# Vision tower, one core: the dense pixel buffer laid out by pairs of patches, all its copies on ScalarE, and extra patch matmuls in the draining iterations

## The chip, the core and the metric

The kernel runs on one core of a Trainium2 chip, as one program with one launch. The metric is the device time of the execution in microseconds (us). Below, PE is TensorE, DVE is VectorE, ACT is ScalarE, POOL is GpSimd and SP is SyncE; PEld is PE's weight load.

## The reference

Everything is in float32. The input `x` is 64 images of 3 x 224 x 224. Each image is cut into 8 x 8 patches of 28 x 28 pixels in 3 colours, and every patch, as a vector of 3 x 28 x 28 values, is multiplied by `W` (128 rows):

```python
patches = X.reshape(B, C, 8, 28, 8, 28).transpose(0, 2, 4, 1, 3, 5).reshape(B, 64, IN_D)
tokens = einsum('bpi,hi->bph', patches, W) + b
tokens = concatenate([cls, tokens], axis=1) * pos_embed
```

The 65 tokens of an image go through a layer norm and a slice attention (8 heads, 32 slice tokens a head, softmax over slices), with a residual; then through a second layer norm and an ordinary attention of 8 heads of 16 with its norm; last through a mixture of 8 experts (128 to 512 to 128, exact gelu), of which each token takes the one with the largest gate logit, and a last norm. The output is 64 x 65 x 128.

## The kernel before, in words

Four images make a group (`GI` = 4, 256 patches, 260 tokens), so there are `G` = 16 groups. The work on a group is a pipeline of eight stages. Body `i` (0 to 22, written out, one after the other in each engine's program) runs the patch products of group `i`, the slice attention of groups `i-1` to `i-3` (A1 to A3) and the second attention, its norm and the routing of groups `i-4` to `i-7` (F1 to F4). Bodies 0 to 15 have patch products. Bodies 16 to 22 only drain the pipeline. After them `pe_tail`, `act_tail`, `dve_tail` and `pool_tail` do the experts, in 40 tiles of 128 tokens.

A body has eight slots, 0 to 7. The order of the work in a slot is written by hand in the `body` function of each engine, and the engines meet only through semaphores. In each slot a unit of four heads of one image passes through the second attention: scores (L913), their maximum and difference on DVE (L1429, L1432), exp on ACT (L1230), transposes on PE (L922), copy to `eT` on ACT, contexts (L933), then a reciprocal and product on DVE into `cx` (L1539, L1544). The unit of slot `s` has its scores there and its transposes and contexts in the next slot. The normed rows `x_ring` of slot 0 (L1411) need `rs_f` from POOL.

Pixels are loaded by SP (`load_pixels`, L461) into one of two halves of `arena`, group by group: the row of a pixel in its patch, of one colour, is the partition (32 c + y), and along the partition lie 256 patches with 28 columns each. PE needs, for each column, the 256 patches side by side. So the pixels are copied into `xd`. The 28 columns are split into 21 (`STEPS`) and 7 (`TAIL`): matmul `s` takes column `s` of the three colours on partitions 0 to 95, and on partitions 96 to 123 one of the 7 last columns of colour `s // 7`. So 21 accumulating matmuls (L902, `patch_products`) of 124 rows by 256 columns make a group's patch products in `ps_t`. Each is recorded as two instructions.

`T_SLOT` = 2, 2, 2, 3, 3, 3, 3, 3 is how many of the 21 run in each slot, `T_FIRST` how many of these run before the transposes of the slot, the others at its end. DVE writes the columns of partitions 0 to 95 slot by slot (`pixel_columns`, L1574 to L1582), each time after PE's products of the group before that read them (`s_pt`). ACT writes the tails (`pixel_tail`, L1185) in slots 4 and 6 for the next group and in slot 0 for the present one. For group 0 ACT does all copies ahead of body 0. DVE reads `ps_t` in slot 7 into `hT` (L1440). `load_pixels` of group `g` waits until the copies of group `g-2` are done. SP stores `h_rows` (L733) once a body, behind the pixel load.

## Time and profile before

| | us |
|---|---|
| median of 3 runs | 1091.77 (1088.0 to 1094.27) |
| the profiled execution, its own time | 1087.78 |
| its span, first to last instruction | 1085.6 |

| engine | busy us | share of the span |
|---|---|---|
| PE | 926.6 | 85% |
| PEld | 800.8 | 74% |
| DVE | 730.7 | 67% |
| ACT | 568.1 | 52% |
| POOL | 394.1 | 36% |

The mean granted clock of PE is 0.831 of its full 2.4 GHz. Busy time is the time with an instruction in the engine. PE's matmuls are pipelined and their ends are modelled, so neighbouring records can overlap. In the lists, "idle before, releaser" is the time that an engine stood still just ahead of an instruction, and whose event ended most of it. A share of the span says little about one stage; what a stage waits for is read in its own stretch of the timeline.

### The profile page before, as it was taken

The page shows a single profiled execution, that of the slowest core. Times are in us where ns is not written, and L with a number is a line of the kernel's source. Part 1 is how long each engine was busy: PE and PEld are TensorE (multiplying, and loading weights), DVE is VectorE, ACT ScalarE, POOL GpSimd, SP SyncE. Part 2 cuts the span into 40 slices and gives each one's busy share as a digit, 9 for nine tenths or more (in the row PEclk, how much of TensorE's full clock was granted, in tenths as well). Part 3 has the DMA queues.
Part 4 walks back from the last instruction along what each step waited for, and adds up shares of the span by engine and source line. Part 5 has one row for each costly group of instructions (what it writes and reads, how often), then busy time and mean ns, then how long its engine had stood idle before and what let it go on. Part 6 is the DMA issues. An engine that isn't in the chain of part 4 may idle for free.

```text
span 1085.6 us, 19938 instructions
## 1 busy us (share of the span) xinstructions
PE 926.6 (85%) x6474; PEld 800.8 (74%) x6475; DVE 730.7 (67%) x2358; ACT 568.1 (52%) x1019; POOL 394.1 (36%) x495
## 2 busy tenths in 40 slices
PE   2678988999898989899999989898999888659881
PEld 1567877878787878778787878787797777558771
DVE  7286585685969696878787787859655565446662
ACT  1856466464746565655646464644424232148770
POOL 6010011222324242332424242524323344539995
PEclk9788869888988989898989898989858665569996
DMA  7784422404040312313040400000000050024334
GB/s 174 188 176 90 90 56 44 90 6 90 6 90 21 80 45 56 70 40 84 19 90 11 90 11 1 12 1 12 9 3 11 1 186 6 8 55 54 52 47 98
DMA packets 75761, 61.65 MB, mean 57 GB/s; under 512 B 8120, under 2 KB 72348, under 8 KB 75484
## 3 DMA queue, kind: packets, MB, share of 16 engines
q1 hardware_dynamic: 64684, 54.58, 21.5%
q0 software_dynamic: 7808, 4.83, 3.4%
q10 hardware_dynamic: 3184, 1.14, 0.6%
q8 instruction: 49, 0.80, 0.3%
q14 instruction: 36, 0.29, 0.1%
HBM read 51.45 MB, written 11.75 MB: 58 GB/s over the span
## 4 chain that ended last, share of the span: by engine, by line
PE 47%; DVE 22%; issue 12%; POOL 8%; SPq 5%; DMA 2%; ACT 2%; POOLq 0%; DVEq 0%; ACTq 0%
PE ps_t L902 7%; PE ps_a L946 5%; DVE xd L1582 4%; PE ps_s L913 4%; PE ps_e L933 4%; PE ps_a L963 4%; POOL rs_m L532 3%; PE ps_a L1060 3%; PE ps_a L977 3%; PE ps_a L1042 2%; PE ps_e L922 2%; DVE bd L1533 2%; SPq L474 2%; PE ps_a L1016 2%; PE ps_f L970 2%
## 5 line engine op out<-in xcount | busy, mean ns | idle before, releaser
L902 PE MATMUL ps_t<-xd,w_tok 124*128 124x256 f32 x672 | 210.2, 436 | 16.3 <-ACT xd L1194 16.3
L1194 ACT ACTIVATE xd<-arena 28x1792 f32<-28x1792 f32 (+2 forms) x56 | 178.2, 3193 | 13.1 <-DMA arena<-in_x 12.3
L1582 DVE COPY xd<-arena 96x512 f32<-96x512 f32 (+1 forms) x120 | 143.3, 1200 | 28.6 <-DMA arena<-in_x 25.1
L902 PEld LDWEIGHTS ps_t<-xd,w_tok 124*128 124x128 f32 x672 | 133.8, 216 | 37.2 <-issue 11.2
L1194 ACT ACTIVATE eT<-ps_e 65x260 f32<-65x260 f32 x128 | 49.1, 383 | 212.5 <-PE ps_e L922 211.0
L1539 DVE RECIPROCAL rcx<-ps_e 65x4 f32<-65x4 f32 x128 | 22.4, 175 | 155.1 <-PE ps_e L933 154.3
L810 POOL TENSOR_TENSOR km<-kT,head_mask 128x260 f32<-128x260 f32 x128 | 81.3, 641 | 124.8 <-PE ps_s L913 124.7
L913 PE MATMUL ps_s<-km,qT 128*65 128x260 f32 x256 | 97.7, 469 | 12.5 <-DVE e L1432 10.3
L922 PEld LDWEIGHTS ps_e<-ident,e 65*65 65x65 f32 x512 | 60.3, 173 | 60.0 <-issue 52.9
L933 PE MATMUL ps_e<-va,eT 65*65 65x17 f32 x1024 | 94.5, 228 | 10.1 <-ACT eT L1194 9.9
L933 PEld LDWEIGHTS ps_e<-va,eT 65*65 65x65 f32 x1024 | 87.5, 165 | 18.4 <-ACT eT L1194 14.6
L802 POOL TENSOR_TENSOR rs_f<-ve_f,mhalf 65x4 f32<-65x4 f32 x32 | 32.7, 1021 | 184.5 <-DVE ve_f L1401 184.4
L866 POOL TENSOR_TENSOR w<-w,mx 65x512 f32<-65x512 f32 x32 | 33.5, 1047 | 162.5 <-DVE mx L1590 158.0
L922 PE MATMUL ps_e<-ident,e 65*65 65x65 f32 x512 | 64.0, 260 | 28.5 <-DVE cx L1544 27.4
L946 PE MATMUL ps_a<-wT,osb 128*128 128x65 f32 x512 | 84.5, 319 | 0.6 <-DVE osb L1561 0.6
L946 PEld LDWEIGHTS ps_a<-wT,osb 128*128 128x128 f32 x512 | 81.3, 238 | 1.7 <-DVE osb L1561 0.8
L1230 ACT ACTIVATE e<-e 65x260 f32<-65x260 f32 x128 | 53.0, 414 | 47.2 <-DVE e L1432 45.7
L1429 DVE TENSOR_REDUCE mx<-ps_s 65x4 f32<-65x260 f32 x128 | 53.5, 418 | 28.2 <-PE ps_s L913 27.9
L527 POOL DMA_INDIRECT h_rows<-osb,idx x40 | 65.3, 1632 | 9.7 <-issue 9.5
L857 POOL DMA_INDIRECT rows_by_expert<-ts,pos_i x64 | 60.5, 945 | 18.4 <-issue 17.9
L1194 ACT ACTIVATE gn<-ps_a 128x1024 f32<-128x1024 f32 (+1 forms) x32 | 32.7, 1021 | 53.0 <-PE ps_a L1042 35.9
L1432 DVE TENSOR_TENSOR e<-ps_s,mx 65x260 f32<-65x260 f32 x128 | 54.3, 424 | 4.4
(244 smaller groups left out, 2003.2 us busy)
## 6 DMA issues: line engine op xcount, KB each, us to landing
arena<-in_x SPq DMA_DIRECT2D x192, 196.0 KB
osb<-rows_by_expert SPq DMA_DIRECT2D x40, 66.0 KB, 1.9
h_rows<-h SPq DMA_DIRECT2D x16, 130.0 KB
out<-h_rows SPq DMA_DIRECT2D x1, 2080.0 KB, 8.8
arena<-in_L_ffn_W SPq DMA_DIRECT2D x1, 2048.0 KB, 9.7
arena<-in_L_tok_W SPq DMA_DIRECT2D x1, 1176.0 KB, 6.0
h_rows<-hT_all SPq DMA_DIRECT2D x2, 512.0 KB
rows_by_expert<-ts,pos_i POOLq DMA_INDIRECT x64, 2.2
```

Of the source, the lines that this page charges most:

```text
L527: pool.indirect_dma_start(h_dram, bass.IndirectOffsetOnAxis(ap=idx[:, d:d + 1], axis=0), zb[:, d, :], None, compute_op=ALU.add).then_inc(s ...
L810: nc.gpsimd.tensor_tensor(km[:, u % 2, :, :], kv, mv, ALU.mult).then_inc(s_km, 1)
L857: pool.indirect_dma_start(xs_dram, bass.IndirectOffsetOnAxis(ap=pos_i[:, 1 - p, b:b + 1], axis=0), ts[:, 1 - p, b, :], None).then_inc(s_sc ...
L902: mm = nc.tensor.matmul(ps_t[:, 0:GI * NPP], w_tok[0:KP, s, :], xd[0:KP, s, :], start=(s == 0), stop=(s == STEPS - 1))
L913: nc.tensor.matmul(ps_s[0:S, 0:UW], qT[:, pq, b * S:(b + 1) * S], km[:, u % 2, :, :].rearrange("p h s -> p (h s)"), start=True, stop=True)\
L922: mm = nc.tensor.transpose(ps_e[0:S, h * S:(h + 1) * S], e2[:, u % 2, h * S:(h + 1) * S], ident[0:S, 0:S])
L933: mm = nc.tensor.matmul(ps_e[0:S, c0 + h * VW:c0 + (h + 1) * VW], eT[:, u % 2, h * S:(h + 1) * S], va[:, pq, b, hd * VW:(hd + 1) * VW], st ...
L946: mm = nc.tensor.matmul(ps_a3[:, b * S:(b + 1) * S], osb[:, b * HH + hh, jj * 128:(jj + 1) * 128], wT[:, pw, b * HH + hh, :], start=True, ...
L1194: nc.scalar.activation(dst, src, ACT.Copy).then_inc(s, 1)
L1429: v.tensor_reduce(mx2[:, slot % 2, :], sv, AX, ALU.max).then_inc(s_s2m, 1)
L1432: v.tensor_tensor(e2[:, slot % 2, :].rearrange("p (h n) -> p h n", h=UH), sv, mx2[:, slot % 2, :].unsqueeze(2).broadcast_to([S, UH, S]), A ...
L1582: v.tensor_copy(xd[0:96, s0:s0 + n, :], px[0:96, s0:s0 + n, :]).then_inc(s_xm, 1)
```

## The change

`xd` gets another layout. Before, the 256 patches of a column lay side by side. Now two neighbouring patches are the innermost dimension, then the 21 columns, then the 128 pairs, so PE's moving operand `xd[0:KP, :, s, :]` is 128 pairs of 8 bytes, 168 bytes apart. The copies are cut otherwise: a third of the 21 columns (7 columns of a chunk `c`) in four pieces, two of 96 partitions and two of 28 partitions, each for half of the patches, so 64 x 2 x 7 = 896 elements. All of them are ACT's: 12 a group, placed by `X_AT`, whose entries are (how many groups ahead, chunk, piece). DVE copies no pixels any more. One semaphore, `s_xq`, counts pieces; `s_xm` and `s_xm0` go. Ahead of body 0 ACT does six pieces of group 0 instead of all its copies.

In bodies 16 to 21 PE issues extra patch matmuls (`warm`), into `ps_t`, which nothing reads any more then. Body 16 has those of `T_FIRST` (12, of two records each), bodies 17 to 21 all of `T_SLOT` (21 each), in the places of the patch products.

```diff
@@ -62,8 +62,10 @@
     VW = DH2 + 1
     T_SLOT = [2, 2, 2, 3, 3, 3, 3, 3]
     T_FIRST = [0, 1, 1, 2, 2, 2, 1, 3]
-    T_AT = [4, 6]
     T_DONE = [4, 6, 8]
+    PIECES = 4
+    X_AT = {0: ((0, 1, 2), (0, 1, 3)), 1: ((0, 2, 0),), 2: ((0, 2, 1),), 3: ((0, 2, 2),), 4: ((0, 2, 3), (1, 0, 0)),
+            5: ((1, 0, 1),), 6: ((1, 0, 2), (1, 0, 3)), 7: ((1, 1, 0), (1, 1, 1))}
     RANK0 = 300
     XR = 4
     assert sum(T_SLOT) == STEPS and G % 2 == 0 and G >= 10
@@ -102,7 +104,7 @@
         b2_bc = arena[:, a0:a0 + E * D].rearrange("p (e n) -> p e n", e=E)
         b1_nat = arena[0:E * HC, a0 + E * D:a0 + E * D + D]
         x_ring = sb("x_ring", [S, XR * GI, D])
-        xd = sb("xd", [T128, STEPS, GI * NPP])
+        xd = sb("xd", [T128, GI * NPP // 2, STEPS, 2])
         hT_all = sb("hT_all", [D, G, R])
 
         ident = sb("ident", [128, 128])
@@ -202,9 +204,7 @@
         s_ldv = sem("wv_blocks_loaded")
         s_gapz = sem("blocks_zeroed")
 
-        s_xm = sem("pixel_columns_dense")
-        s_xm0 = sem("first_pixel_columns_dense")
-        s_xq = sem("pixel_tail_dense")
+        s_xq = sem("pixel_columns_dense")
         s_pt = sem("patch_products_by_slot")
         s_hT = sem("tokens_transposed")
         s_hTc = sem("tokens_transposed_kept")
@@ -461,9 +461,7 @@
         def load_pixels(eng, g, p, zeroed=None):
 
             if g >= 2:
-                eng.wait_ge(s_xm0, 8)
-                upto(eng, s_xm, 8, g - 3)
-                upto(eng, s_xq, C, g - 2)
+                upto(eng, s_xq, C * PIECES, g - 2)
             for b in range(GI):
                 if zeroed is not None:
                     eng.wait_ge(*zeroed[b])
@@ -734,8 +732,7 @@
 
             bodies(sp, body)
 
-            upto(sp, s_xm, 8, G - 2)
-            upto(sp, s_xq, C, G - 1)
+            upto(sp, s_xq, C * PIECES, G - 1)
             sp.dma_start(w1_sb[:, :, 0:HID], w1.rearrange("e c n -> c e n")).then_inc(s_moew, 16)
             sp.dma_start(w2_sb, w2.rearrange("e (c p) n -> p e c n", p=D)).then_inc(s_moew, 16)
             sp.dma_start(b1_nat, b1.rearrange("e (c n) -> (e c) n", c=HC)).then_inc(s_moew, 16)
@@ -893,16 +890,19 @@
                     upto(pe, s_hT, 1, g - 1)
                 s0, n_, n0_ = sum(T_SLOT[:slot]), T_SLOT[slot], T_FIRST[slot]
                 for s in range(s0, s0 + n0_) if half == 0 else range(s0 + n0_, s0 + n_):
-                    if s == s0:
-                        if g == 0:
-                            pe.wait_ge(s_xm0, slot + 1)
-                        upto(pe, s_xm, 8, g - 1, slot + 1)
                     if s == s0 or s % TAIL == 0:
-                        upto(pe, s_xq, C, g, s // TAIL + 1)
-                    mm = nc.tensor.matmul(ps_t[:, 0:GI * NPP], w_tok[0:KP, s, :], xd[0:KP, s, :],
+                        upto(pe, s_xq, C * PIECES, g, (s // TAIL + 1) * PIECES)
+                    mm = nc.tensor.matmul(ps_t[:, 0:GI * NPP], w_tok[0:KP, s, :], xd[0:KP, :, s, :],
                                           start=(s == 0), stop=(s == STEPS - 1))
                     if s == s0 + n_ - 1:
                         mm.then_inc(s_pt, 1)
+
+            def warm(i, n):
+
+                if i == G and n > 0:
+                    pe.wait_ge(s_hT, G)
+                for k in range(n):
+                    nc.tensor.matmul(ps_t[:, 0:GI * NPP], w_tok[0:KP, k, :], xd[0:KP, :, k, :], start=True, stop=True)
 
             def scores(g, u, pq):
                 b = u // 2
@@ -982,6 +982,8 @@
                             nc.tensor.matmul(ps_f[:, 0:R], wk_aug[:, :], xaT[:, :], start=True, stop=True).then_inc(s_kp, 1)
                     if T:
                         patch_products(i, p, slot, 0)
+                    elif G <= i < LAST - 1:
+                        warm(i, T_FIRST[slot])
                     if slot == 0 and A1:
                         upto(pe, s_hT, 1, g1)
                         upto(pe, s_sub1, 2, g1 - 1)
@@ -1125,6 +1127,8 @@
                         mm.then_inc(s_rp, 1)
                     if T and 0 < slot < 6:
                         patch_products(i, p, slot, 1)
+                    elif G < i < LAST - 1:
+                        warm(i, T_SLOT[slot] - T_FIRST[slot])
 
 
             pe.wait_ge(s_wt, TB)
@@ -1176,29 +1180,29 @@
             act.dma_start(bout_col[:, :], bout.rearrange("(n o) -> n o", o=1)).then_inc(s_ld[4], 16)
             act.dma_start(temp_bc, row(temp.rearrange("a h b c -> (a h b c)"))).then_inc(s_ld[4], 16)
             act.preload_act_table(ACT.Exp)
-            def pixel_columns(g, k):
-
-                s0, n = sum(T_SLOT[:k]), T_SLOT[k]
-                px = xbuf[g % 2].rearrange("p (a n) -> p n a", n=PS)
-                copy(xd[0:96, s0:s0 + n, :], px[0:96, s0:s0 + n, :], s_xm0)
-
-            def pixel_tail(g, c):
-
-                if c == 0:
+            def pixel_columns(g, c, k):
+
+                if c == 0 and k == 0:
                     act.wait_ge(s_x[g % 2], (g // 2 + 1) * 16 * C * GI)
-                upto(act, s_pt, 8, g - 1, T_DONE[c])
-                px = xbuf[g % 2].rearrange("p (a n) -> p n a", n=PS)
-                copy(xd[96:96 + PS, c * TAIL:(c + 1) * TAIL, :], px[32 * c:32 * c + PS, STEPS:PS, :], s_xq)
+                if k == 0:
+                    upto(act, s_pt, 8, g - 1, T_DONE[c])
+                px = xbuf[g % 2].rearrange("p (a r n) -> p a r n", r=2, n=PS)
+                dense = xd[:, :, :, :].rearrange("p a s r -> p a r s")
+                n = GI * NPP // 4
+                a0, s0 = k % 2 * n, c * TAIL
+                if k < 2:
+                    copy(dense[0:96, a0:a0 + n, :, s0:s0 + TAIL], px[0:96, a0:a0 + n, :, s0:s0 + TAIL], s_xq)
+                else:
+                    copy(dense[96:96 + PS, a0:a0 + n, :, s0:s0 + TAIL],
+                         px[32 * c:32 * c + PS, a0:a0 + n, :, STEPS:PS], s_xq)
 
             def copy(dst, src, s):
                 nc.scalar.activation(dst, src, ACT.Copy).then_inc(s, 1)
 
-            pixel_tail(0, 0)
-            for k in range(4):
-                pixel_columns(0, k)
-            pixel_tail(0, 1)
-            for k in range(4, 8):
-                pixel_columns(0, k)
+            for k in range(PIECES):
+                pixel_columns(0, 0, k)
+            for k in range(2):
+                pixel_columns(0, 1, k)
 
             def body(i, j, p):
                 g1, g2, g3, f1, f2, f3 = (i - k for k in range(1, 7))
@@ -1317,10 +1321,9 @@
                         upto(act, s_oxp, 4, g3, slot + 1)
                         upto(act, s_oTp, 1, g3 - 1)
                         copy(oxT[:, slot, :], ps_a3[:, 0:R], s_ox)
-                    if slot == 0 and T:
-                        pixel_tail(i, 2)
-                    if slot in T_AT and on(i, -1):
-                        pixel_tail(i + 1, T_AT.index(slot))
+                    for ahead, c, k in X_AT[slot]:
+                        if on(i, -ahead):
+                            pixel_columns(i + ahead, c, k)
 
             act.wait_ge(s_gapz, 2)
             bodies(act, body)
@@ -1567,19 +1570,6 @@
                             upto(dve, s_gtp, 1, f3)
                             v.tensor_tensor(glb[:, :, :], ps_f[0:S, 0:GI * E].rearrange("p (b n) -> p b n", b=GI),
                                             bg_bc[:, :].unsqueeze(1).broadcast_to([S, GI, E]), ALU.add).then_inc(s_gt, 1)
-                    if slot == 0 and T and i > 0:
-                        pixel_columns(i, 7)
-                    if slot > 0 and on(i, -1):
-                        pixel_columns(i + 1, slot - 1)
-
-            def pixel_columns(g, k):
-
-                if k == 0:
-                    dve.wait_ge(s_x[g % 2], (g // 2 + 1) * 16 * C * GI)
-                s0, n = sum(T_SLOT[:k]), T_SLOT[k]
-                upto(dve, s_pt, 8, g - 1, k + 1)
-                px = xbuf[g % 2].rearrange("p (a n) -> p n a", n=PS)
-                v.tensor_copy(xd[0:96, s0:s0 + n, :], px[0:96, s0:s0 + n, :]).then_inc(s_xm, 1)
 
             def weight_sums(g1, r):
```

## Rows read from the trace of the kernel before

**Rows 1.** The page, part 1: busy time of each engine.

```profile
PE 926.6 (85%) x6474; PEld 800.8 (74%) x6475; DVE 730.7 (67%) x2358; ACT 568.1 (52%) x1019; POOL 394.1 (36%) x495
```

**Rows 2.** Groups by line and shape: busy us, mean ns | idle before, releasers.

```profile
L902 PE MATMUL ps_t<-xd,w_tok 124*128 124x256 f32 x672 | 210.2, 436 | 16.3 <-ACT xd L1194 16.3
L1194 ACT ACTIVATE xd<-arena 28x1792 f32<-28x1792 f32 x48 | 167.4, 3488 | 13.1 <-DMA arena<-in_x 12.3
L1582 DVE COPY xd<-arena 96x768 f32<-96x768 f32 x75 | 115.8, 1546 | 3.1 <-PE ps_t L902 3.0
...
L1582 DVE COPY xd<-arena 96x512 f32<-96x512 f32 x45 | 27.6, 623 | 25.5 <-DMA arena<-in_x 25.1 <-PE ps_t L902 0.5
...
L1194 ACT ACTIVATE gn<-ps_a 128x1024 f32<-128x1024 f32 x16 | 16.4, 1024 | 17.1 <-PE ps_a L1016 17.1
...
L1194 ACT ACTIVATE xd<-arena 96x768 f32<-96x768 f32 x5 | 7.7, 1594 | 0.0
```

**Rows 3.** Timeline of PE, body 11 and slots 0, 1 of 12: start, us.

```profile
498.12 0.62 PE L913 MATMUL ps_s<-km,qT 128*65 128x260 f32 x2 [1.08 <-DVE e L1432]
...
528.38 0.60 PE L913 MATMUL ps_s<-km,qT 128*65 128x260 f32 x2
...
532.89 0.65 PE L933 MATMUL ps_e<-va,eT 65*65 65x17 f32 x8 [0.35 <-ACT eT L1194]
...
540.18 0.42 PE L922 MATMUL ps_e<-ident,e 65*65 65x65 f32 x4 [1.38 <-DVE cx L1544]
...
543.24 0.62 PE L913 MATMUL ps_s<-km,qT 128*65 128x260 f32 x2
...
549.28 0.62 PE L913 MATMUL ps_s<-km,qT 128*65 128x260 f32 x2 [1.09 <-DVE e L1432]
```

**Rows 4.** Windows of body 11: length, busy by engine (x), PEclk, DMA.

```profile
499.00:550.00 51.00, 47.35 (x359) 41.06 (x358) 39.63 (x120) 29.54 (x48) 17.69 (x22) 0.90 0.24 54
...
499.80:509.90 10.10, 10.10 (x50) 8.89 (x50) 9.01 (x31) 6.24 (x9) 1.79 (x2) 0.50 0.44 102
509.90:538.80 28.90, 28.26 (x225) 24.15 (x223) 19.02 (x56) 16.90 (x31) 9.14 (x11) 1.00 0.25 53
```

**Rows 5.** Timeline of PE, body 15 and slots 0, 1 of 16.

```profile
733.20 0.60 PE L913 MATMUL ps_s<-km,qT 128*65 128x260 f32 x2
...
745.74 0.63 PE L913 MATMUL ps_s<-km,qT 128*65 128x260 f32 x2
...
747.93 0.69 PE L1001 MATMUL ps_a<-ident,w 65*128 65x65 f32 x8 [0.89 <-DVE osb L1561]
...
749.79 0.63 PE L913 MATMUL ps_s<-km,qT 128*65 128x260 f32 x2
```

**Rows 6.** Timeline of DVE and ACT, slots 0 and 1 of bodies 12 and 16.

```profile
549.05 1.70 DVE L1411 TENSOR_SCALAR x_ring<-h,mv_f,rs_f 65x128 f32<-65x128 f32 x4
...
749.65 2.88 DVE L1411 TENSOR_SCALAR x_ring<-h,mv_f,rs_f 65x128 f32<-65x128 f32 x4 [0.25 <-POOL rs_f L802]
...
753.49 0.38 ACT L1194 ACTIVATE eT<-ps_e 65x260 f32<-65x260 f32 x1
```

**Rows 7.** Chain that ended last, body 11: start, us, what.

```profile
513.93 0.87 PE ps_t L902 x4
```

**Rows 8.** Chain that ended last, bodies 1 and 2.

```profile
58.42 9.50 DMA arena<-in_x
...
79.45 1.19 PE ps_t L902 x4
```

**Rows 9.** Windows: bodies 2 to 4, 16, 17 to 20, 21 with 22.

```profile
79.00:187.00 108.00, 95.15 (x541) 82.53 (x539) 70.79 (x150) 64.22 (x72) 10.54 (x11) 0.84 0.32 70
750.00:795.00 45.00, 39.78 (x291) 34.41 (x290) 30.25 (x107) 18.51 (x42) 16.16 (x20) 0.75 0.03 7
795.00:935.00 140.00, 125.90 (x830) 106.04 (x828) 76.45 (x286) 44.01 (x110) 57.65 (x70) 0.62 0.12 41
935.00:955.00 20.00, 9.60 (x68) 8.54 (x66) 7.86 (x44) 1.16 (x3) 7.66 (x9) 0.50 0.03 7
```

## The prediction

> **What bounds the kernel now.** I read the page first. PE is busy 85% of the span, DVE 67%, and neither the DMA nor ACT is near its end [rows 1]. The span has three parts. Patch bodies run from the start to about 745 us. The draining bodies 16 to 22 follow, up to about 955 us, and then the expert tiles, which the change doesn't touch. From body 5 on every patch body takes 51.2 us (549.28 - 498.12, [rows 3]), one pattern repeated.
>
> In that pattern PE has no idle time from slot 1 to the middle of slot 4. From slot 5 on it waits for DVE: 1.38 us for cx and 1.09 us for e, and before them 0.35 us for ACT's eT [rows 3]. With shorter ones between, that is over 3 us a body in which PE stands still for others. DVE has next to no idle time there, and its 96x768 copies of pixel columns (L1582), 1.55 us each, lie inside that dense stretch [rows 2]. The windows of one body show a second cost: PE runs at 2.4 GHz, except for 10.1 us after the waits, in which the granted clock is 0.50 (1.2 GHz) although PE is 100% busy [rows 4]. Half of 10.1 us, 5.05 us a body, is what the low clock costs.
>
> **What leaves DVE.** Eight copies a body: three of 96x512 at 0.62 us and five of 96x768 at 1.55 us, 9.6 us of DVE's 39.6 [rows 2, 4]. What this is worth can be read from the trace, for body 15 has no next group to copy. From the scores of slot 5 to those of the next body's slot 0 it takes 745.74 - 733.20 = 12.54 us, where body 11 takes 543.24 - 528.38 = 14.86. From slot 0 to slot 1 it is 749.79 - 745.74 = 4.05 us against 549.28 - 543.24 = 6.04 [rows 3, 5]. Body 16's slot 0 lacks two patch products, but PE idled 0.89 us there for DVE's osb [rows 5], and two products (0.85 us) fit into that. So the gain is 2.3 + 1.9 = **4.2 us a body**. A little stays late: x_ring, which took 1.70 us in body 12 and 2.88 us in body 16, where it ran beside POOL's xr and km [rows 6].
> By the Trainium skill (SBUF — State Buffer, Who interferes with whom) a DVE operation in a two-port mode and a GpSimd one lock each other out for a whole instruction. By that rule the removed copies free POOL too, and x_ring now starts inside POOL's work in each body; the 1.2 us is in the 4.2 already.
>
> **What comes to ACT.** Three tail copies at 3.49 us (10.5 us a body) go, and twelve copies of 896 elements come: six on 96 partitions, six on 28. The old copies read one element every 112 bytes. The two ACT shapes [rows 2] give (3488 - 1594) / (1792 - 768) = 1.85 ns an element. ACT's contiguous 128x1024 copy takes 1.0 ns an element. The new ones read runs of 7 and write every second element. So one costs between 896 x 1.0 = 0.9 us and 896 x 1.85 = 1.7 us, and I take 1.0, near the contiguous row, as the runs are contiguous on the read side. That makes 12 us a body, ACT from 29.5 [rows 4] to 31 of some 47 us. It is hidden behind PE, but not freely. In slot 0 ACT waits for x_ring, which ended at 752.5 in body 16; xa and oxT follow, and two copies more put the eT of slot 1, which ran at 753.5 [rows 6], to about 755.5. At 2.4 GHz PE wants it at 754.3, so a new wait of about 1.2 us is likely in slot 1. At 1.2 GHz PE comes later and nothing waits.
>
> **What PE reads.** Each of the 672 records streams 256 columns. Four of them back to back take 0.87 us at 2.4 GHz [rows 7] (the records overlap, hence their longer mean in [rows 2]), so 0.83 ns a column, 1.67 ns for a pair of neighbouring floats. Pairs now lie 168 bytes apart. No row has PE reading like this. Below, nothing; above, one separate fetch of 1.85 ns for every element, as in ACT's strided rows: 256 x 1.85 = 474 against 213 ns, +0.26 us on 42 records, +10.9 us a body. If one fetch brings the pair, it is 1.85 against 1.67 ns, +11%, 1.0 us a body. I take 0.5 us, between nothing and that.
> The Trainium skill (SBUF — State Buffer, Specifications) wants two hits in each 16-byte line for full bandwidth. The old copies have one, the pairs two. By the page PE pays nothing, and the sum would be 5 us better.
>
> **What moves.** The buffer is now free at slot 4 instead of slot 0, and is wanted again at slot 4 instead of slot 1: the same distance of a body. SP's pixel loads are issued half a body later, still ahead of the h_rows store of slot 6, so nothing queued behind them on SP comes late. ACT now waits for pixels at slot 4 with exp and eT queued behind; that matters only in body 1.
>
> **Sum**, against the profiled execution's 1087.8 us (span 1085.6):
> - Start. Group 2's pixels still land at 67.9, behind SP's queue. ACT then needs four copies and one exp, so PE enters body 2's patch products at about 72.6 instead of 79.45 [rows 8]: -6.8.
> - Bodies 2 to 4: PE idles 108 - 95 = 12.9 us, in the dense ends of each body [rows 9]. I take two thirds: -8.5.
> - Bodies 5 to 14: 4.2 - 0.5 = 3.7 each. Of the 5.05 us of low clock I take a quarter, 1.3, as the long waits of slots 7 and 0 go but one of 1.2 us comes. Ten bodies at 5.0: -50.
> - Draining bodies [rows 9]. PE's work is its busy time times its clock: 39.8 x 0.75 = 29.8 us in body 16, 125.9 x 0.62 = 78.1 in 17 to 20, at full clock. The change adds 12 and 84 passes of 0.43 us, 5.2 and 36.1. At 0.90, the clock of whole bodies that have such passes (10.1 us of 51 at half), that is 38.9 + 126.9, with some 3 + 9 us of waits that passes don't cover: 178 against 185, -7. Body 21: ten passes stand ahead of waits too short to hide them (+4) and its 9.6 busy us run faster (-2): together -5.
>
> 1087.8 - 6.8 - 8.5 - 50 - 5 = 1017.5. The median of the runs shown, 1091.8, is 4.0 above the profiled execution, so against it **1021.5 us**. Its own range is 1000 to 1045.
>
> **Rivals.**
> 1. *The clock holds.* If the waits that remain don't let it fall, bodies 5 to 14 gain 7.6 each with the shorter slots 1 and 2 (76), body 15 about 4, bodies 2 to 4 14, and the drain 20: 1087.8 - 6.8 - 14 - 76 - 4 - 20 + 4 = 971. For it: in the 28.9 us at full clock the longest wait was 0.35 us, and the clock stayed [rows 3, 4]. Against it: the eT of slot 1. Chance 0.27.
> 2. *PE reads single elements*, +10.9 us a body on an engine that is the bound: 10 x (10.9 - 4.2) = 67, six other bodies about 40, the drain 96 x 0.52 = 50 less 5, start -7: about 1235, slower. It decides from a record of 0.31 us (4.2 / 42 = 0.10 more). Chance 0.08.
> 3. *The extra passes don't raise the clock.* At the drain's own 0.75 and 0.62 they cost 7 + 58, body 21 another 9, and cover perhaps 7 of idle time: +67. The total is 1087.8 - 65 + 67 + 4 = 1094, as slow as before or slower. For it: body 17 ran long stretches at half clock nearly without idle time. Against it: the same products in slots 1 to 4 of every patch body see full clock. Chance 0.07.
> 4. *ACT's copies cost 1.7 us.* Then ACT has +10 us a body, blocks of 3.4 us ahead of eT in slots 0, 1, 5 and 7, and PE waits there instead: half or more of the gain goes, 1060. Chance 0.08.
> 5. *Nothing comes of it*: DVE's place is taken by a wait of the same length (POOL's four indirect sends sit in slot 6). Chance 0.03.
> The forecast keeps 0.47.
>
> **The numbers.** 0.5% (5 us) is about what a measurement can tell. Faster: forecast, rivals 1 and 4, 0.47 + 0.27 + 0.08 = 0.82, and a little of rival 3, 0.01: 0.83. Same: half of 3 and most of 5, 0.05. Slower: 0.12. The range from 965 to 1055 holds the forecast, rival 1 and the better part of 4.
>
> **What would show it.** Body period about 46; DVE idle in slots 5 to 7; waits for cx under 0.5 us; ACT copies near 1.0 us; PE records of L902 at 0.21 to 0.24 us apart; half-clock stretch of some 8 us a body; drain clock near 0.9 and body 18 no shorter than 33 us. It is wrong if L902's records lengthen past 0.3 us, if the new pieces cost over 1.5 us, or if the low clock vanishes altogether (then rival 1).

## The result, and the profile after

The changed kernel takes **1039.52 us** (median of 4 runs, 1033.76 to 1046.12) against 1090.74 for the kernel before (4 runs): a ratio of 0.9531, 95% interval 0.945 to 0.9611. Measured again beside the experiments it took 1041.21 us, 0.9571 (0.9533 to 0.9608). The prediction was 1021.5 us, range 965 to 1055. The profiled execution below, the slowest of the four, took 1046.12 us with a span of 1044.3, 41.3 less than that of before.

Busy time of each engine, then the groups that answer to [rows 1, 2], with busy us, mean ns and idle time before:

```profile
PE 926.5 (89%) x6708; PEld 784.4 (75%) x6709; DVE 616.0 (59%) x2238; ACT 589.2 (56%) x1155; POOL 391.7 (38%) x495
```

```profile
L895 PE MATMUL ps_t<-xd,w_tok 124*128 124x256 f32 x672 | 215.8, 443 | 14.6 <-ACT xd L1200 14.6
...
L1200 ACT ACTIVATE xd<-arena 96x896 f32<-96x896 f32 x96 | 105.7, 1125 | 26.7 <-DMA arena<-in_x 25.9
L1200 ACT ACTIVATE xd<-arena 28x896 f32<-28x896 f32 x96 | 102.7, 1108 | 1.5
...
L1414 DVE TENSOR_SCALAR x_ring<-h,mv_f,rs_f 65x128 f32<-65x128 f32 x64 | 42.5, 722 | 4.7 <-POOL rs_f L799 4.6
```

DVE lost 115 us of work and ACT gained 21. A piece costs 1.12 us on 96 partitions and 1.11 on 28. x_ring went from 510 ns a piece to 722.

**One steady body.** PE's timeline around slot 1 of body 12, and the same spot of body 13, to set beside [rows 3]:

```profile
483.10 1.13 PE L895 MATMUL ps_t<-xd,w_tok 124*128 124x256 f32 x4
484.07 0.40 PE L922 MATMUL ps_e<-ident,e 65*65 65x65 f32 x4
...
505.51 1.95 PE L963 MATMUL ps_a<-xn,w 65*128 65x128 f32 x16
...
508.28 0.42 PE L922 MATMUL ps_e<-ident,e 65*65 65x65 f32 x4 [0.34 <-DVE cx L1547]
...
511.29 1.06 PE L933 MATMUL ps_e<-va,eT 65*65 65x17 f32 x8 [1.42 <-ACT eT L1200]
...
552.80 0.63 PE L913 MATMUL ps_s<-km,qT 128*65 128x260 f32 x2
```

What DVE, POOL and ACT did just ahead of that wait:

```profile
504.90 2.88 DVE L1414 TENSOR_SCALAR x_ring<-h,mv_f,rs_f 65x128 f32<-65x128 f32 x4 [0.24 <-POOL rs_f L799]
```

```profile
504.76 1.28 POOL L826 TENSOR_TENSOR xr<-x_ring,bo_bc 65x512 f32<-65x512 f32 x1
506.00 1.19 POOL L807 TENSOR_TENSOR km<-kT,head_mask 128x260 f32<-128x260 f32 x2
```

```profile
507.82 0.63 ACT L1200 ACTIVATE xa<-x_ring 65x508 f32<-65x508 f32 x1 [2.23 <-DVE x_ring L1414]
508.35 0.36 ACT L1200 ACTIVATE oxT<-ps_a 128x260 f32<-128x260 f32 x1
508.74 2.09 ACT L1200 ACTIVATE xd<-arena 28x896 f32<-28x896 f32 x2
510.86 0.38 ACT L1200 ACTIVATE eT<-ps_e 65x260 f32<-65x260 f32 x1
```

And the windows of that body (length, busy by engine, PEclk, DMA), beside [rows 4]:

```profile
505.04:511.10 6.06, 4.50 (x39) 3.82 (x37) 5.85 (x21) 3.78 (x7) 3.16 (x4) 1.00 0.01 3
511.10:517.90 6.80, 6.61 (x34) 5.73 (x35) 4.15 (x14) 3.42 (x8) 0.62 (x1) 0.50 0.00 0
517.90:552.80 34.90, 34.87 (x292) 29.75 (x290) 22.45 (x78) 24.56 (x45) 13.83 (x17) 1.00 0.35 78
```

These rows tell one story. The long waits of slots 5 to 0 are gone. DVE's x_ring runs beside POOL's xr and km and takes 2.88 us, ACT stands 2.23 us for it, then does xa, oxT and two pixel pieces before eT, and PE waits 1.42 us for that eT. From 0.2 us before the end of this wait the granted clock is 0.50 (1.2 GHz) for 6.8 us, against some 10.1 us before. A body takes 552.80 - 505.04 = 47.8 us (the row before 505.51 is L913's, at 505.04) against 51.2.

The pattern isn't the same in every body and execution. In the trace of the second measurement (a_again below) bodies 7 and 8 have the same wait and yet a granted clock of 1.00 throughout, and take 44.7 and 44.9 us. These are the wait of body 7 and the windows of both:

```profile
273.16 0.65 PE L933 MATMUL ps_e<-va,eT 65*65 65x17 f32 x8 [1.41 <-ACT eT L1200]
```

```profile
267.40:312.10 44.70, 42.96 (x360) 36.72 (x360) 32.34 (x112) 31.65 (x58) 17.73 (x22) 1.00 0.28 61
312.10:357.00 44.90, 43.05 (x360) 36.72 (x360) 32.36 (x112) 31.71 (x58) 17.59 (x22) 1.00 0.27 61
```

So 6.8 us at half clock cost a body about 3 us (47.8 against 44.7).

**The start.** ACT's pieces of group 2, and PE's entry into body 2, beside [rows 8]:

```profile
67.71 1.12 ACT L1200 ACTIVATE xd<-arena 96x896 f32<-96x896 f32 x1 [4.19 <-DMA arena<-in_x]
```

```profile
72.58 2.05 PE L895 MATMUL ps_t<-xd,w_tok 124*128 124x256 f32 x4 [0.79 <-ACT xd L1200]
```

**The drain.** Windows from slot 1 of body 16 on (at 696.6; slot 1 of body 17 is at 742.8). The drain's end is read from the DMA rows that blank the experts' rows, at 914.78 (955.37 before).

```profile
696.60:742.80 46.20, 42.78 (x342) 36.07 (x341) 33.72 (x116) 19.85 (x46) 18.80 (x23) 0.93 0.03 7
742.80:782.80 40.00, 38.72 (x330) 33.90 (x328) 22.28 (x82) 15.63 (x37) 12.56 (x16) 0.99 0.03 8
782.80:862.80 80.00, 73.42 (x484) 58.79 (x483) 40.07 (x146) 19.84 (x55) 31.40 (x40) 0.83 0.19 65
862.80:914.80 52.00, 44.51 (x266) 35.24 (x264) 20.08 (x95) 5.85 (x17) 18.53 (x23) 0.76 0.02 6
```

```profile
914.78 4.50 SPq L479 DMA_DIRECT2D rows_by_expert<-blank_rows  x4
```

The clock is well above the 0.62 of before [rows 9], and yet from slot 1 of body 16 to the blanked rows it takes 218.2 us, where the kernel before takes 205.1 (955.4 - 750.3).

The two profiled executions, stage by stage, marked by the first L963 of slot 1 of each body:

| stage | before | after | difference | forecast |
|---|---|---|---|---|
| start, to body 2 | 82.2 | 76.2 | -6.0 | -6.8 |
| bodies 2 to 4 | 111.2 | 104.9 | -6.3 | -8.5 |
| bodies 5 to 14 | 510.0 | 467.7 | -42.3 | -50 |
| body 15 | 46.9 | 47.8 | +0.9 | 0 |
| drain, body 16 to the blanked rows | 205.1 | 218.2 | +13.1 | -5 |
| expert tiles | 130.2 | 129.5 | -0.7 | 0 |

### The profile page after: what moved, and what is told of

It reads as the page before. It is cut to its first block, busy times and chain, and to the rows that moved or that the text cites. A ratio compares the mean times of both kernels' runs of the same rounds, so it can differ in the third digit from the quotient of the medians.

```text
span 1044.3 us, 20280 instructions
## 1 busy us (share of the span) xinstructions
PE 926.5 (89%) x6708; PEld 784.4 (75%) x6709; DVE 616.0 (59%) x2238; ACT 589.2 (56%) x1155; POOL 391.7 (38%) x495
## 4 chain that ended last, share of the span: by engine, by line
PE 49%; issue 15%; POOL 14%; DVE 9%; ACT 5%; SPq 4%; DMA 3%; ACTq 0%; POOLq 0%; DVEq 0%
PE ps_t L895 8%; PE ps_t L905 5%; PE ps_e L933 5%; PE ps_s L913 4%; POOL rs_m L530 4%; DVE x_ring L1414 4%; PE ps_a L946 3%; POOL rows_by_expert L854 3%; PE ps_a L1062 3%; PE ps_a L977 3%; PE ps_a L1044 3%; ACT xd L1200 2%; PE ps_a L1018 2%; PE ps_e L922 2%; SPq L472 2%
## 5 line engine op out<-in xcount | busy, mean ns | idle before, releaser
L895 PE MATMUL ps_t<-xd,w_tok 124*128 124x256 f32 x672 | 215.8, 443 | 14.6 <-ACT xd L1200 14.6
L1200 ACT ACTIVATE xd<-arena 96x896 f32<-96x896 f32 x192 | 208.4, 1116 | 28.3 <-DMA arena<-in_x 25.9
L895 PEld LDWEIGHTS ps_t<-xd,w_tok 124*128 124x128 f32 x672 | 129.9, 209 | 41.3 <-issue 16.8
L933 PE MATMUL ps_e<-va,eT 65*65 65x17 f32 x1024 | 86.5, 219 | 19.7 <-ACT eT L1200 19.3
L933 PEld LDWEIGHTS ps_e<-va,eT 65*65 65x65 f32 x1024 | 78.6, 150 | 28.5 <-ACT eT L1200 24.0
L913 PE MATMUL ps_s<-km,qT 128*65 128x260 f32 x256 | 87.8, 427 | 1.0 <-POOL km L807 0.9
L922 PEld LDWEIGHTS ps_e<-ident,e 65*65 65x65 f32 x512 | 52.6, 151 | 38.3 <-issue 26.2
L905 PE MATMUL ps_t<-xd,w_tok 124*128 124x256 f32 x234 | 80.7, 466 | 0.0
L946 PE MATMUL ps_a<-wT,osb 128*128 128x65 f32 x512 | 71.0, 284 | 0.9 <-DVE osb L1564 0.9
L946 PEld LDWEIGHTS ps_a<-wT,osb 128*128 128x128 f32 x512 | 67.9, 203 | 2.1 <-DVE osb L1564 1.1
L922 PE MATMUL ps_e<-ident,e 65*65 65x65 f32 x512 | 56.1, 236 | 9.8 <-DVE cx L1547 9.1
```

The lines of the kernel that those rows point to most:

```text
L895: mm = nc.tensor.matmul(ps_t[:, 0:GI * NPP], w_tok[0:KP, s, :], xd[0:KP, :, s, :], start=(s == 0), stop=(s == STEPS - 1))
L905: nc.tensor.matmul(ps_t[:, 0:GI * NPP], w_tok[0:KP, k, :], xd[0:KP, :, k, :], start=True, stop=True)
L913: nc.tensor.matmul(ps_s[0:S, 0:UW], qT[:, pq, b * S:(b + 1) * S], km[:, u % 2, :, :].rearrange("p h s -> p (h s)"), start=True, stop=True)\
L922: mm = nc.tensor.transpose(ps_e[0:S, h * S:(h + 1) * S], e2[:, u % 2, h * S:(h + 1) * S], ident[0:S, 0:S])
L933: mm = nc.tensor.matmul(ps_e[0:S, c0 + h * VW:c0 + (h + 1) * VW], eT[:, u % 2, h * S:(h + 1) * S], va[:, pq, b, hd * VW:(hd + 1) * VW], st ...
L946: mm = nc.tensor.matmul(ps_a3[:, b * S:(b + 1) * S], osb[:, b * HH + hh, jj * 128:(jj + 1) * 128], wT[:, pw, b * HH + hh, :], start=True, ...
```

## The experiments

Ratios are each against the kernel before on the same chip, where it took 1087.5 to 1090.4 us. Of most kernels six executions were timed, of b_warm twelve, of a_single two. The spans by stage are read from one profiled execution each. Cut lines of code are marked by three dots.

**a_nowarm.** The extra passes out:

```
-                    elif G <= i < LAST - 1:
-                        warm(i, T_FIRST[slot])
...
-                    elif G < i < LAST - 1:
-                        warm(i, T_SLOT[slot] - T_FIRST[slot])
```

> The changed kernel without the extra patch passes of the draining bodies. Theory 1 (from the changed kernel's trace: from slot 1 of body 16 to the dropped DMA row after the last body it took 218.7 us against 205.6 before): the passes cost PE more time than the higher clock gives back, so without them the drain is some 13 us shorter, the whole about 1026 us and the drain's granted clock back near 0.6 to 0.75. Rival (the prediction's drain term): the passes gain 5 us in the drain, and without them the kernel takes about 1045; then the 13 us come from the rest of the change. Bodies 5 to 14 keep their 47.7 us by both.

Measured: 1031.96 us, ratio 0.9459 (0.9417 to 0.95). From body 17 to the blanked rows it takes 898.5 - 742.2 = 156.3 us, as the kernel before does (156.4), against 172.0 with passes. The clock is low, as before:

```profile
693.40:742.20 48.80, 43.46 (x313) 37.78 (x312) 33.61 (x116) 19.68 (x45) 18.72 (x23) 0.73 0.03 7
742.20:782.20 40.00, 37.32 (x260) 34.01 (x258) 19.06 (x70) 15.20 (x36) 11.94 (x15) 0.71 0.03 8
782.20:898.50 116.30, 94.12 (x612) 76.80 (x611) 61.84 (x251) 28.77 (x75) 50.67 (x62) 0.57 0.14 48
```

A clock of 0.57 without passes is faster here than 0.8 with them.

**b_warm.** The passes alone, in the kernel before:

```
+                for k in range(n):
+                    nc.tensor.matmul(ps_t[:, 0:GI * NPP], w_tok[0:KP, k, :], xd[0:KP, k, :], start=True, stop=True)
```

> The kernel before plus the extra patch passes alone (reading its own xd, same counts and places). Theory 1: slower than before by 10 to 13 us, about 1102. The prediction's drain term: faster by about 5 us, 1086. Third possibility: about 0 here and a cost in the changed kernel alone, where each pass reads pairs at +11%: 96 passes of 0.43 us at +11% are only 4.6 us, so that could not make 13.

Measured: 1083.79 us, ratio 0.994 (0.9913 to 0.9967): 5.6 us faster. Theory 1 fell here. The passes as such gain what was forecast; something in the changed kernel makes them dear. The windows from slot 1 of body 17 (789.8) to the blanked rows (943.4):

```profile
789.80:829.80 40.00, 38.68 (x326) 34.50 (x324) 22.86 (x83) 16.05 (x38) 13.23 (x17) 0.97 0.03 8
829.80:889.80 60.00, 56.11 (x422) 47.04 (x422) 34.88 (x130) 17.23 (x48) 25.16 (x32) 0.90 0.25 86
889.80:943.40 53.60, 44.30 (x333) 36.53 (x331) 24.45 (x109) 8.01 (x23) 24.04 (x30) 0.91 0.03 8
```

153.6 us at 0.90 to 0.97, where the changed kernel has 172.0 at 0.76 to 0.99.

**a_early.** ACT's pieces of slot 0 ahead of its wait for x_ring:

```
                    if slot == 0:
+                        for ahead, c, k in X_AT[slot]:
+                            if on(i, -ahead):
+                                pixel_columns(i + ahead, c, k)
                        if F1:
                            upto(act, s_x2, 1, f1)
...
-                    for ahead, c, k in X_AT[slot]:
-                        if on(i, -ahead):
-                            pixel_columns(i + ahead, c, k)
+                    if slot > 0:
+                        for ahead, c, k in X_AT[slot]:
+                            if on(i, -ahead):
+                                pixel_columns(i + ahead, c, k)
```

> The changed kernel with ScalarE's two pixel copies of slot 0 moved ahead of its wait for x_ring, into 2.2 us in which it stands idle. Theory A (the wait of 1.41 us for eT in slot 1 makes the clock fall, as the trace has the fall right behind it): the wait goes, the clock holds, and a body loses the 1.4 us and half of the 6.2 us at half clock: 47.7 to about 43.2 us, ten bodies and some others 40 to 50 us, total about 990 to 1000. Rival B (the clock falls once a body whatever the wait): only 1 to 1.4 us a body, total about 1025. Rival C: PE then waits as long for the next thing (x_ring's own chain, xa, xaT), and nothing changes.

Measured: 1003.46 us, ratio 0.9179 (0.9134 to 0.9224), 36 us better than the changed kernel by one move in ACT's order (of its six executions one, at 1018.5 us, lies apart; without it the median is 1001.3). ACT around slot 0, and the windows of one body:

```profile
484.79 2.09 ACT L1200 ACTIVATE xd<-arena 28x896 f32<-28x896 f32 x2
486.98 0.63 ACT L1200 ACTIVATE xa<-x_ring 65x508 f32<-65x508 f32 x1
487.52 0.36 ACT L1200 ACTIVATE oxT<-ps_a 128x260 f32<-128x260 f32 x1
487.90 0.38 ACT L1200 ACTIVATE eT<-ps_e 65x260 f32<-65x260 f32 x1
```

```profile
484.70:528.60 43.90, 42.97 (x359) 36.49 (x358) 32.20 (x112) 31.59 (x58) 17.57 (x22) 1.00 0.26 63
...
661.00:683.00 22.00, 22.00 (x118) 19.93 (x118) 13.31 (x51) 5.62 (x14) 4.46 (x7) 0.55 0.00 1
```

The two pieces fit into idle time, eT follows at once, the longest wait of PE in the body is 0.58 us, and the granted clock is 1.00 throughout. So it is in nine of bodies 5 to 14; in body 13 it was 0.50 for 3.4 us. 47.7 to 43.9 us a body: theory A, a little short of its 43.2. The total stays above its 990 to 1000 because of the second row. In body 16 the clock fell behind a wait of 0.89 us for DVE's osb and stayed low for 20.5 us (660.3 to 680.8) with PE fully busy, so that body took 53.9 us instead of 46.2.

**b_tinydve.** In the kernel before, VectorE's copies cut to 4 of 256 patches from group 6 on. The rest of each column keeps old pixels, so this kernel's output is not the model's; it only prices DVE's load:

```
+                w_ = 4 if g >= 6 else GI * NPP
-                v.tensor_copy(xd[0:96, s0:s0 + n, :], px[0:96, s0:s0 + n, :]).then_inc(s_xm, 1)
+                v.tensor_copy(xd[0:96, s0:s0 + n, 0:w_], px[0:96, s0:s0 + n, 0:w_]).then_inc(s_xm, 1)
```

> The kernel before, in which VectorE's copies of pixel columns move only 4 of the 256 columns from group 6 on (it leaves the rest of these columns as they were, so the patch products are taken from old pixels); instructions and semaphores stay. It prices VectorE's load alone. By the prediction's term a body gains 4.2 us from waits that go, and 1.3 or so of low clock: period 51.2 to about 45.7, bodies 5 to 14 together some 50 to 55 us, total about 1037. Rival: if the clock then holds, 51.2 - 4.2 - 5.05 = 42, total about 1000. Rival: if another engine (ACT's 10.5 us of tail copies in three blocks of 3.5) sets the waits, less than 2 us a body.

Measured: 1060.56 us, ratio 0.9734 (0.9689 to 0.9778). Bodies 7 to 14 take 48.6 us each in the trace: DVE's load alone is worth 2.6 us a body there, waits and clock together, not 5.5. That is rough: the six executions lie between 1044.8 and 1064.7 us, and the trace is of the fastest. What stands in its way:

```profile
521.16 0.63 ACT L1194 ACTIVATE xa<-x_ring 65x508 f32<-65x508 f32 x1 [2.63 <-DVE x_ring L1411]
521.69 0.37 ACT L1194 ACTIVATE oxT<-ps_a 128x260 f32<-128x260 f32 x1
522.08 3.46 ACT L1194 ACTIVATE xd<-arena 28x1792 f32<-28x1792 f32 x1
525.57 0.38 ACT L1194 ACTIVATE eT<-ps_e 65x260 f32<-65x260 f32 x1
```

```profile
526.00 0.65 PE L933 MATMUL ps_e<-va,eT 65*65 65x17 f32 x8 [2.79 <-ACT eT L1194]
```

It is the same eT of slot 1, late by a whole tail copy. Body 15, from which the 4.2 us was read, has no ACT copies for a next group either, so that number held part of ACT's side too.

**a_again.** The changed kernel once more, nothing edited.

> The changed kernel again, unaltered, beside the others on one chip, since its four runs fell into two groups (1034 and 1045 us) and the run without the extra passes (1032) can only be compared through the kernel before. Theory 1 (passes cost time in the changed kernel): 1036 to 1046, above the 1032 without them. Rival (they cost nothing; the profiled execution was an unlucky one): 1026 to 1034.

Measured: 1041.21 us, ratio 0.9571 (0.9533 to 0.9608), apart from a_nowarm's interval: the passes cost the changed kernel 9 us by the medians, 12 by the ratios.

**a_early_nowarm.** Both edits above.

> Both edits: ScalarE's two pixel copies of slot 0 ahead of its wait for x_ring, and no extra passes in the draining bodies. If the passes cost 7 to 13 us in the changed kernel: 1003.5 less that, 990 to 996. If the passes gain as they did in the kernel before (-5.6 us): 1009. Bodies 5 to 14 stay at 43.9 us at a granted clock of 1.00.

Measured: 994.56 us, ratio 0.9153 (0.9117 to 0.9189). By the medians that is 8.9 us below a_early, but the ratios differ by 0.0026 only (3 us) and their intervals overlap. So it isn't shown by the total that the passes cost a_early as much as they cost the changed kernel. In the two traces the stretch from slot 1 of body 16 to the blanked rows is 218 us with passes and 200 without.

**a_early_flat.** The order of the dense buffer turned back, with all copies on ACT and the two pieces early:

```
-        xd = sb("xd", [T128, GI * NPP // 2, STEPS, 2])
+        xd = sb("xd", [T128, STEPS, GI * NPP])
...
-                dense = xd[:, :, :, :].rearrange("p a s r -> p a r s")
+                dense = xd[:, :, :].rearrange("p s (a r) -> p a r s", r=2)
```

> The changed kernel with the two copies early, and the dense buffer in its old order (step, then patch), so that TensorE reads its 256 columns side by side, while ScalarE's twelve copies write elements 1024 bytes apart. Theory 1 (TensorE takes one fetch of 1.85 ns per pair against 1.67 for two neighbours): four records back to back go from 0.97 to 0.87 us, a body loses 1.0 us, 43.9 to 42.9, if ScalarE's pieces (1.12 us now, up to 0.54 us longer each) stay hidden. Rival 2: the pieces at 1.66 us put eT late again, a wait above 1 us returns and the clock falls: 46 or more, total above 1010.

Measured: 1061.44 us, ratio 0.977 (0.9732 to 0.9808), 58 us slower than a_early. PE's four records, and ACT's pieces:

```profile
501.36 1.03 PE L895 MATMUL ps_t<-xd,w_tok 124*128 124x256 f32 x4
502.23 0.40 PE L922 MATMUL ps_e<-ident,e 65*65 65x65 f32 x4
```

```profile
L1200 ACT ACTIVATE xd<-arena 96x896 f32<-96x896 f32 x96 | 165.1, 1760 | 15.9 <-DMA arena<-in_x 15.0
```

The four records are back at 502.23 - 501.36 = 0.87 us, as both theories had it, but the piece costs 1.76 us and a body 47.7: rival 2 of this expectation. PE waits for xa and eT again (1.43, 1.01, 0.43 and 0.89 us in one body). The pair order costs PE 1.0 us a body and saves ACT 12 x 0.64 = 7.7.

**a_single.** The dense buffer by patch, then step:

```
-        xd = sb("xd", [T128, GI * NPP // 2, STEPS, 2])
+        xd = sb("xd", [T128, GI * NPP, STEPS])
...
-                    mm = nc.tensor.matmul(ps_t[:, 0:GI * NPP], w_tok[0:KP, s, :], xd[0:KP, :, s, :],
+                    mm = nc.tensor.matmul(ps_t[:, 0:GI * NPP], w_tok[0:KP, s, :], xd[0:KP, :, s],
```

> The changed kernel with the dense buffer by patch, then step: TensorE reads every element 168 bytes from the last, ScalarE writes runs of 7 as it reads them. If each separate element costs TensorE its own fetch of 1.85 ns (as in ScalarE's strided rows), four records back to back take 1.90 us, 42 of them 10 us a body more: the total passes 1200. If TensorE's rate doesn't depend on the stride, 0.87 to 0.97 us as now, and ScalarE's pieces drop from 1.12 towards 0.9 us: the total at or below the changed kernel's.

Measured: 1295.65 and 1332.65 us, on average 1314.15. In the trace, of the first, at a granted clock of 1.00:

```profile
598.82 2.40 PE L895 MATMUL ps_t<-xd,w_tok 124*128 124x256 f32 x4
601.03 0.42 PE L922 MATMUL ps_e<-ident,e 65*65 65x65 f32 x4
```

Four records take 2.21 us, so 2.16 ns a column, where pairs take 0.97 / 1024 = 0.95 ns and neighbours 0.85. A separate element is dearer still than the 1.85 ns of ACT's rows. PE has no idle time in bodies 5 to 14 of this kernel, and yet in each of bodies 6 to 14 the granted clock falls to 0.50 for 6.8 us or longer, as here in body 9:

```profile
511.60:518.40 6.80, 6.80 (x35) 5.95 (x35) 3.29 (x15) 3.96 (x6) 0.67 (x1) 0.50 0.00 1
```

**a_warmflat.** The passes read neighbours; the patch products are as changed:

```
+                xf = xd[0:KP, :, :, :].rearrange("p a s r -> p (a s r)")
-                    nc.tensor.matmul(ps_t[:, 0:GI * NPP], w_tok[0:KP, k, :], xd[0:KP, :, k, :], start=True, stop=True)
+                    nc.tensor.matmul(ps_t[:, 0:GI * NPP], w_tok[0:KP, k, :], xf[:, k * GI * NPP:(k + 1) * GI * NPP], start=True, stop=True)
```

> The changed kernel whose extra passes (117 in the draining bodies, two records each) read 256 neighbouring columns of the dense buffer instead of pairs 168 bytes apart; what they read doesn't matter, nobody reads the result. The changed kernel takes 1041.2 with its passes and 1032.0 without them, while the kernel before gained 5.6 with them. If the pairs cost only their own reading, (0.97 - 0.87) / 2 = 0.05 us a pass, it is 117 x 0.05 = 5.9 us, total 1035. If they also keep the granted clock down (0.59 to 0.83 in the last 80 us of the drain, against 0.86 to 0.97 in the kernel before with passes), up to 16 to 18 us come back, total 1023 to 1026.

Measured: 1030.14 us, ratio 0.9444 (0.9403 to 0.9486): against a_again 11 us come back by the medians and 14 by the ratios, of which reading explains 5.9. The windows from slot 1 of body 17 to the blanked rows, 159.6 us:

```profile
738.10:778.10 40.00, 38.66 (x325) 34.48 (x324) 22.75 (x83) 16.04 (x38) 13.12 (x17) 0.97 0.03 8
778.10:858.10 80.00, 73.82 (x560) 61.31 (x559) 46.60 (x178) 21.50 (x62) 32.58 (x41) 0.91 0.19 65
858.10:897.70 39.60, 32.77 (x193) 26.42 (x193) 12.71 (x61) 3.79 (x11) 16.77 (x20) 0.76 0.03 8
```

In the middle 80 us the clock is 0.91, against 0.83 in the changed kernel's. So pairs in the passes went with a lower clock too, and by this trace that is the larger half of what they cost (a_again's trace has the same 172 us from body 17 on). With 1030.1 against 1032.0 without passes, the intervals overlap: here the passes gain 2 us or nothing.

**a_warm17.** Passes in bodies 16 and 17 alone (`G <= i < G + 2`).

> The changed kernel with the extra passes in bodies 16 and 17 alone. By the traces with and without passes, bodies 16 and 17 gain 2.6 and about 5 us from them, and bodies 18 to 22 lose some 20. So against the kernel without passes (1032.0) about 7 us faster, 1024 to 1026. Rival: the clock that bodies 16 and 17 hold is paid for later, or the waits of body 18 return longer, and it is no faster than 1032.

Measured: 1019.49 us, ratio 0.9349 (0.9311 to 0.9387), 12.5 us below a_nowarm, more than expected. From body 17 to the blanked rows 889.6 - 740.0 = 149.6 us, the shortest of all: 156.3 without passes, 159.6 and 172.0 with passes to the end. So in the changed kernel the passes pay in bodies 16 and 17 and cost in the later ones.

**a_early_warm17flat.** That, with the two pieces early and the passes reading neighbours.

> ScalarE's two copies early, extra passes in bodies 16 and 17 alone and reading neighbouring columns. From 994.6 (early, no passes): less 5 to 8 us, 987 to 990, if body 16 doesn't fall to half clock behind its wait of 0.89 us for osb (it did with the pair passes: 54 us at 0.72). Rival: that wait makes it fall here too, and the total stays at 994 to 1002.

Measured: 994.45 us, ratio 0.9116 (0.9072 to 0.916): the rival. Body 16 takes 53.8 us at 0.72 here too. The interval overlaps that of a_early_nowarm, so with the two pieces early no gain of the passes is shown.

**a_early_only17.** As the last, without body 16's passes (`elif i == G + 1`).

> ScalarE's two copies early, and passes (side by side) in body 17 alone. Body 16 then takes 46.6 us as without passes, against 53.8 with them (both mostly at half clock). If the passes of body 17 still raise its clock: 994.5 - 7.2 = 987, faster than every kernel so far. If it takes the passes of body 16 to raise it, body 17 stays near a clock of 0.54, its 21 passes cost 0.43 us more each at half clock, and the total is 1000 or above.

Measured: 1004.4 us, ratio 0.9221 (0.9183 to 0.926): the total of the second case. The passes of body 17 (from 711.0) begin at half clock:

```profile
704.90:722.90 18.00, 18.00 (x88) 16.10 (x89) 8.41 (x27) 3.85 (x10) 4.11 (x5) 0.50 0.00 0
722.90:751.00 28.10, 27.84 (x231) 24.66 (x229) 14.52 (x55) 12.14 (x28) 10.50 (x13) 0.98 0.04 11
```

The body doesn't stay at half clock, as that case had it, but is at 0.98 from 722.9 on. Body 16 takes 48.4 us against 46.6 in a_early_nowarm, and the stretch behind it 160.9 against 153.8.

The best kernels of the study are a_early_nowarm and a_early_warm17flat, 994.6 and 994.5 us, which their intervals don't separate: 45 us below the changed kernel, and 8.5% and 8.8% below the kernel before.

## Why the prediction came out as it did

By its own steps, in the order of the sum:

- **Start**, -6.8: right. PE entered body 2 at 72.58 (forecast 72.6), behind four pieces of ACT as described; -6.0 at slot 1.
- **Bodies 2 to 4**, -8.5: -6.3 in the profiled execution. The same stretch differs by some us between executions of like kernels (slot 1 of body 5 at 181.1 here, 178 to 184 in the experiments without a change before it), so this is not told from the forecast.
- **DVE's waits**, 4.2 a body (its own rows give 2.3 + 2.0, so 4.3): the gain was there and its size was wrong. b_tinydve has 2.6 for DVE's load in its trace, clock included. The yardstick, body 15, also lacks ACT's copies; and the sum left out its own next wait: the text expected about 1.2 us for eT in slot 1 and never took it off the 4.2. It measured 1.42. PE's idle time fell from 51.2 - 47.5 = 3.7 to 47.7 - 45.9 = 1.8 us a body, 1.9 and not 4.2.
- **x_ring**, late by 1.2 us in each body: right, 2.88 us against 1.70, and it is part of the chain that makes eT late. But the 1.2 us was not "in the 4.2 already": both stretches of the yardstick end at the scores of slot 1 (749.79 and 549.28), and body 16's x_ring ran from 749.65 to 752.53. By the Trainium skill (SBUF — State Buffer, Who interferes with whom) a two-port DVE operation and a GpSimd one exclude each other, and the trace agrees in that the slow x_ring is the one beside POOL.
- **ACT's piece**, 1.0 us: measured 1.12. a_early_flat priced the other bound: 1.76 us and 1061 us in all, with rival 4 at 1.7 and 1060. The closeness is partly luck, as that kernel also has the early pieces and the cheaper reads.
- **PE's read**, 0.5 us a body: mis-sized. Four records take 0.97 us for 0.87, so 42 take 1.0 us more: near the case of one fetch a pair, 1.89 ns against the 1.85 worked out. (The row of 0.87 us gives 0.85 ns a column, not the 0.83 of the prediction, so that case came to 0.8 us and not 1.0.) I halved it without a row that spoke for the half. By the Trainium skill (SBUF — State Buffer, Specifications) full bandwidth needs two hits in a 16-byte line, and each cross to a new line pays a penalty. The prediction took the first half as enough; the record, 11% longer, decides against that for PE here.
- **Low clock**, 1.3 a body: 6.8 us at half clock for 10.2 give back 1.7 by the prediction's own rule of a half (by the bodies of a_again, 3 us for 6.8, about 1.5).
- Together a body gained 3.4, not 5.0: 1.9 of idle time and 1.7 of clock, less 1.0 of reads; the remaining 0.8 isn't resolved. Ten bodies brought 42, not 50. In a_again's trace they brought 49 (460.8 us), because the clock held in two bodies and fell for a shorter time in another, so part of the miss in the profiled execution is chance.
- **The drain**, -5: the step that failed, with its sign. It measured +13.1, 18 of the 29 us by which the sum missed the profiled execution (-41.3 for -70.3). b_warm shows that the argument on passes and clock held for the kernel before (-5.6 us). It left out that in the changed kernel each pass reads pairs (117 passes, 5.9 us), though the text had that price for the patch products, and it took a clock of 0.90 for all of it, where the trace has 0.83 and 0.76. a_warmflat returns 11 us by the order of the passes' reads alone.
- **Rival 1**, the clock holds: its arithmetic was right and its condition wasn't met. It had 51.2 - 7.6 = 43.6 us a body; a_early, where the eT wait is gone, has 43.9 at a clock of 1.00. The prediction named that very wait as the reason against it, and a_early bears it out: the wait went and the clock held. The wait alone doesn't decide, though, as bodies 7 and 8 of a_again show (44.7 and 44.9 us at 1.00 with it). Its 971 wasn't reached by a_early (1003), as body 16 and the drain didn't follow.
- **Rival 2**, single elements: a_single's usual body of 58.2 us is near 51.2 - 4.2 + 10.9 = 57.9, by luck: the reads cost 42 x (0.55 - 0.22) = 14 us and not 10.9, and PE's waits went altogether. The total of 1314 is far above the 1235: in the trace (1296) bodies 5 to 14 took 78 us more than before (67 put down), what lies ahead of them 40 and what lies behind 90.

The forecast thus lay 18 us low, and inside its own range: that DVE's and ACT's relief shortens the patch bodies was right, the drain had the wrong sign, DVE's waits were put too high and PE's reads too low, and the low clock came back a little more than forecast.

**What stays open.** The same wait of 0.89 us for osb at the start of body 16 was followed by full clock in the changed kernel, by some 20 us of half clock in a_early and a_early_warm17flat and by 10 us in a_early_nowarm and a_early_only17; no run tells what decides. Nor does one tell why the clock held behind the 1.41 us of a_again's body 7, or why it fell in a_single without a wait. Why the passes with pairs went with a lower clock than those with neighbours isn't shown either. The changed kernel's drain has two long waits for cx (1.68 and 1.49 us, at 786.5 and 826.3), that of a_warmflat only one (1.62 us): the pairs may act on the clock by themselves, or only by shifting what waits for what.

## What to carry to other kernels

Where an engine is relieved, write down the next wait that the text itself foresees, subtract it, and ask if a reorder removes it: here two copies moved into 2.2 us of idle time were worth 36 us, where the whole change had brought 51. Read a yardstick (a body that lacks the work) for everything else that it lacks too. Filler work meant to hold the clock is to be priced with its own reads and at both clock levels, body by body: in the changed kernel it paid in bodies 16 and 17 and cost in the later ones, and with the two copies moved no gain of it was left to measure.

## What the runs showed of the hardware that I had not expected

- PE's moving operand has a price by stride: 256 fp32 columns at 2.4 GHz take 0.22 us side by side (0.85 ns a column), 0.24 in pairs 168 bytes apart (1.89 ns a pair), 0.55 as single elements 168 bytes apart (2.16 ns each).
- ACT's copy of 896 elements, read in runs of 7, takes 1.12 us when it writes every second element, and 1.76 when the writes lie 1024 bytes apart. Writing runs of 7 as well (a_single), it takes 1.01 to 1.08.
- In most bodies of the changed kernel the granted clock fell to 0.50 at a wait of 1.4 us, and in nearly all bodies whose longest wait was 0.58 us it stayed at 1.00. It also stayed at 1.00 behind 1.41 us (a_again, body 7), and fell for 6.8 us in bodies of a_single in which PE had no idle time. At half clock PE was busy nearly throughout, for 3.4 to 20.5 us, before it rose.
